# Two weight blocks loaded in halves of the contraction, halo V staged apart, and more of the output projection woven into attention

**Profiler page.** How to read it: one execution, slowest core, us unless ns; L and a number is a source line. 1 busy time by engine, 2 the same in 40 slices (tenths; PEclk the granted TensorE clock), 3 DMA queues, 4 the chain that set the end, 5 groups by cost and what they waited for, 6 DMA issues and landing times.

```text
span 2236.6 us, 31074 instructions; the slowest of 8 cores (2198.4 to 2236.6 us)
## 1 busy us (share of the span) xinstructions
PE 2081.5 (93%) x10688; PEld 1007.6 (45%) x10688; DVE 990.5 (44%) x2408; ACT 581.5 (26%) x990; POOL 117.9 (5%) x177
## 2 busy tenths in 40 slices
PE   6799789999999999999998687999999999999997
PEld 2344334445555444555554243444444444444443
DVE  0110006777787777878777653111113331111124
ACT  0220015545555545555555330000000000000002
POOL 4000000000000000000000000000000000000000
PEclk9999989999999999999999899999999999999999
DMA  9993955788977878887888749755547943333307
GB/s 152 170 151 58 169 95 101 122 133 136 138 130 134 134 125 125 140 136 127 133 132 148 123 80 166 136 94 94 95 76 128 175 79 75 71 72 72 71 21 298
DMA packets 407450, 269.29 MB, mean 120 GB/s; under 512 B 358272, under 2 KB 366592, under 8 KB 405248
## 3 DMA queue, kind: packets, MB, share of 16 engines
q0 software_dynamic: 49744, 162.11, 42.3%
q1 hardware_dynamic: 357552, 105.20, 26.7%
HBM read 324.24 MB, written 16.78 MB: 152 GB/s over the span
## 4 chain that ended last, share of the span: by engine, by line
PE 62%; DMA 16%; DVE 9%; issue 6%; another core or an unknown queue 4%; ACT 2%; DVEq 1%; SPq 0%; ACTq 0%; POOL 0%; POOLq 0%
PE PS L413 20%; PE PS L348 17%; DMA R<-R 12%; PE PS L267 9%; PE PS L250 8%; PE PS L322 4%; DVE PS L542 3%; DMA KV<-R 2%; DVE PS L539 2%; DMA R<-wo_r 1%; DVE R L557 1%; ACT R L473 1%; DVE PS L547 1%; PE PS L301 1%
## 5 line engine op out<-in xcount | busy, mean ns | idle before, releaser
L267 PE MATMUL PS<-XB,R 128*128 128x512 bf16 x2816 | 669.6, 381 | 1.7 <-ACT R L447 1.7
L413 PE MATMUL PS<-R,KV 128*128 128x512 bf16 x2048 | 460.9, 380 | 1.6 <-DVE XB L605 1.6
L348 PE MATMUL PS<-R,KV 128*128 128x512 bf16 x1840 | 399.2, 380 | 11.9 <-DMA R<-wo_r 11.9
L267 PEld LDWEIGHTS PS<-XB,R 128*128 128x128 bf16 x2816 | 266.9, 98 | 257.8 <-issue 7.2
L473 ACT ACTIVATE R<-PS,nmax 128x1152 bf16<-128x1152 f32 x256 | 311.9, 1218 | 246.2 <-DVE rcp L555 206.4
L250 PE MATMUL PS<-XB,R 128*128 128x512 bf16 x1280 | 289.6, 388 | 50.8 <-DMA R<-wquad 29.9
L413 PEld LDWEIGHTS PS<-R,KV 128*128 128x128 bf16 x2048 | 200.7, 98 | 244.3 <-issue 4.2
L348 PEld LDWEIGHTS PS<-R,KV 128*128 128x128 bf16 x1840 | 180.4, 98 | 230.4 <-issue 14.5
L250 PEld LDWEIGHTS PS<-XB,R 128*128 128x128 bf16 x1280 | 125.8, 99 | 214.2 <-issue 74.0
L547 DVE TENSOR_SCALAR_CACHE_REDUCE PS<-PS,nmid 128x256 f32<-128x256 f32 (+6 forms) x224 | 199.8, 892 | 44.1 <-DVE PS L542 44.1
L322 PE MATMUL PS<-R,KV 128*128 128x256 bf16 x1152 | 151.4, 278 | 66.0 <-DMA R<-R 49.9
(11 more groups left out here) (72 smaller groups left out, 1236.7 us busy)
## 6 DMA issues: line engine op xcount, KB each, us to landing
R<-wsl POOLq DMA_DIRECT2D x44, 1024.0 KB, 9.2
R<-wo_r POOLq DMA_DIRECT2D x32, 1024.0 KB, 16.8
R<-w_r POOLq DMA_DIRECT2D x32, 1024.0 KB, 14.3
R<-wquad POOLq DMA_DIRECT2D x16, 1024.0 KB, 44.0
y<-R SPq DMA_DIRECT2D x16, 1024.0 KB, 5.2
XB<-xt POOLq DMA_DIRECT2D x16, 512.0 KB, 35.7
XB<-xt POOLq DMA_DIRECT2D x4, 2048.0 KB, 24.8
XB<-xo POOLq DMA_DIRECT2D x8, 1024.0 KB, 26.2
```

The costliest lines, as they stand in the source:

```text
L267: mm = t.matmul(bank(6 + n % 2), slot_w(i, kc), XB[:, kc * 1024 + half * 512:kc * 1024 + half * 512 + 512], start=(kc == 0), stop=(kc == D ...
L348: mm = t.matmul(bank(bk), dview[:, kc, tt * 128:(tt + 1) * 128], wblk(ob % 2, kc, 0, 512), start=(kc == k0), stop=(kc == k1 - 1))
L413: mm = t.matmul(bank(m % 6), zst, wblk(ob % 2, kc, 0, 512), start=(kc == 0), stop=False)
```

**Timings so far.**

| what | us |
|---|---|
| three runs | 2227.68, 2221.79, 2218.98 |
| median | 2221.79 |
| profiled execution's own time | 2238.14 |
| its span, the slowest core (core 2) | 2236.6 |
| spans of the eight cores | 2198.4 to 2236.6 |
| TensorE matmul busy (PE) | 2081.5 (93% of the span) |
| VectorE busy (DVE) | 990.5 (44%) |
| ScalarE busy (ACT) | 581.5 (26%) |
| chain that ended last, PE's share | 62% |
| the same, DMA's share | 16% |

**Task.**

```python
q, k, v = x @ wq, x @ wk, x @ wv
q, k = _rope(q, pos), _rope(k, pos)
scores = einsum(q, k) * sm_scale          # allowed: j <= i and j > i - 1024
out = einsum(softmax(where(allowed, scores, neg)), v) @ wo
x = _layernorm(x + out)
h = x @ W.T + b + sel(x @ A[:r].T @ B[:, :r].T for r in (8, 16, 32, 64)) * routing_weights
y = _layernorm(x + h)
```

**Change tried.** Quads 0 and 1 are computed in two parts of the contraction. First quad 1 with the first half of x and of its weights (pieces 0 to 7); ScalarE copies the eight half sums to SBUF; then quad 0, whole; then quad 1's second half, and VectorE adds the half sums in PSUM before ScalarE copies the banks out. The loads are in that order; the table of the halo's rotary factors comes ahead of quad 1's last two chunks.
Halo V (quads 2 and 3) is copied to a place of its own for each of the 16 jobs (`vstage`, in the cells of the own K), so that these copies wait for no transpose. VectorE waits for the 16 transposes before the rope of quad 4.
Output block 0 has six tiles woven in from u=240 (10.5 matmuls a unit). Block 1's weights go to x's buffer, in four loads tied to units 245, 248, 251 and 254; the residual's first load waits for unit 242 and the second for unit 256, where both followed block 0's weights at once. Blocks 2 and 3 are loaded a block earlier.

```diff
-VT_AT = [np.cumsum([k == "v" and n % 2 == par for n, k in enumerate(KINDS)]).tolist() for par in range(2)]
+VHALO = [n for n in range(NQUADJ) if KINDS[n] == "v" and n < 32]
+VT_AT = [np.cumsum([k == "v" and n % 2 == par and n >= 32 for n, k in enumerate(KINDS)]).tolist()
+         for par in range(2)]
...
+def wo_upto(u):
+    return 0 if u <= 240 else ((u - 240) * 21) // 2
...
-WO0_ORDER = (4, 5, 6, 7, 0, 1, 2, 3)
-WO0_BANK = {4: 6, 5: 7, 6: 0, 7: 1, 0: 2, 1: 3, 2: 4, 3: 5}
+WO0_ORDER = (3, 4, 5, 0, 1, 2, 6, 7)
+
+
+def blk_of(o):
+    return 0 if o == 0 else (o + 1) % 2
+
+
+def wcount(o):
+    if blk_of(o):
+        return o // 2 + 1
+    return 3 if o == 0 else (o + 5) // 2
...
+        def vstage(n):
+            i = n - VHALO[0]
+            a = (i // 2 + 1) * SLOT + 1024 + (i % 2) * 512
+            return KV[:, a:a + 512]
+
+        def half_sum(b):
+            a = ((b // 2 + 1) * SLOT + 2048) // 2 + (b % 2) * 512
+            return KVf[:, a:a + 512]
+
+        def vsrc(n):
+            return vstage(n) if n in VHALO else raw(n)
...
         def part(t):
-            a = PART0 // 2 + t * 512
-            return Rf[:, a:a + 512]
+            a = t * 2048 + 512
+            return XBf[:, a:a + 512]
+
+        def wchunk(o, kc):
+            if o == 1:
+                a = (kc // 4) * D + 2048 + (kc % 4) * 512
+                return XB[:, a:a + 512]
+            return wblk(blk_of(o), kc, 0, 512)
...
+            def opening():
+                for c in range(8):
+                    t.wait_ge(s_q0[c], 32)
+                    for b in range(8):
+                        mm = quad_mms(1, b, 2 * c, 2 * c + 2, 0, 15)
+                        if c == 7:
+                            mm.then_inc(s_hp, 1)
+                for c in range(2):
+                    t.wait_ge(s_h[c], 16)
+                    for b in range(8):
+                        if c == 0:
+                            t.wait_ge(s_hs, b + 1)
+                        mm = quad_mms(0, b, 8 * c, 8 * c + 8, 0, 31)
+                    mm.then_inc(s_wf, 1)
+                for c in range(8, 16):
+                    t.wait_ge(s_q0[c], 32)
+                    for b in range(8):
+                        mm = quad_mms(0, b, 2 * c, 2 * c + 2, 0, 31)
+                        if c == 15:
+                            mm.then_inc(s_job, 1)
+                    if c == 11:
+                        mm.then_inc(s_wf, 1)
+                for c in range(2, 4):
+                    t.wait_ge(s_h[c], 16)
+                    for b in range(8):
+                        if c == 2:
+                            t.wait_ge(s_ev, b + 1)
+                        mm = quad_mms(1, b, 8 * c, 8 * c + 8, 16, 31)
+                        if c == 3:
+                            mm.then_inc(s_job, 1)
+                    if c == 2:
+                        mm.then_inc(s_wf, 3)
...
-            for q in range(5):
+            opening()
+            for q in range(2, 5):
                 quad(q)
...
-                        wo_partial((u - 240) * 7, (u - 240) * 7 + 5)
+                    w0, w1 = wo_upto(u), wo_upto(u + 1)
+                    wm = min(w1, w0 + 6)
+                    wo_partial(w0, wm)
...
+                    wo_partial(wm, w1)
...
+            def wo_mm(ob, tt, k0, k1, first=0, last=31):
                 for kc in range(k0, k1):
-                    mm = t.matmul(bank(bk), dview[:, kc, tt * 128:(tt + 1) * 128],
-                                  wblk(ob % 2, kc, 0, 512), start=(kc == k0), stop=(kc == k1 - 1))
-                    if tt == 7 and kc in (7, 15, 23):
+                    mm = t.matmul(bank(tt), dview[:, kc, tt * 128:(tt + 1) * 128],
+                                  wchunk(ob, kc), start=(kc == first), stop=(kc == last))
+                    if tt == 7 and ob > 0 and kc in (7, 15, 23):
                         mm.then_inc(s_wf, 1)
                 return mm
...
-            t.wait_ge(s_spd, 3)
-            wo_open(4, 6)
+            t.wait_ge(s_spd, 5)
+            wo_mm(0, 6, 0, 28)
             av(126)
-            t.wait_ge(s_spd, 4)
-            wo_open(5, 7)
+            t.wait_ge(s_spd, 6)
+            wo_mm(0, 7, 0, 28).then_inc(s_wf, 3)
             av(127)
             t.wait_ge(s_exp, NU)
-            wo_open(6, 0)
-            t.wait_ge(s_dcp, NP)
-            wo_close(4, 6)
-            wo_close(5, 7)
-            wo_close(6, 0)
-            wo_mm(0, 7, 1, 0, 32).then_inc(s_wj, 1)
-            for tt in range(4):
-                wo_mm(0, tt, WO0_BANK[tt], 28, 32).then_inc(s_wj, 1)
+            for tt in WO0_ORDER:
+                if tt == 3:
+                    t.wait_ge(s_dcp, NP - 1)
+                if tt == 2:
+                    t.wait_ge(s_dcp, NP)
+                wo_mm(0, tt, 28, 32, first=0 if tt > 5 else 28).then_inc(s_wj, 1)
+            for c in range(4):
+                t.wait_ge(s_w1x[c], 16)
...
                     if ob == 1:
-                        prev = [x for x in WO0_ORDER if WO0_BANK[x] == tt][0]
-                        t.wait_ge(s_wev, WO0_ORDER.index(prev) + 1)
+                        t.wait_ge(s_wev, WO0_ORDER.index(tt) + 1)
...
-                    if tt == 0:
+                    if tt == 0 and ob > 1:
                         for c in range(4):
-                            t.wait_ge(s_w[ob % 2][c], 16 * (3 + ob // 2))
-                    wo_mm(ob, tt, tt, 0, 32).then_inc(s_wj, 1)
+                            t.wait_ge(s_w[blk_of(ob)][c], 16 * wcount(ob))
...
@@ -432,9 +502,15 @@
             def evict(n):
                 kind = KINDS[n]
                 bk = n % 8 if n < NQUADJ else 6 + n % 2
-                a.wait_ge(s_job, n + 1)
+                if 8 <= n < 16:
+                    a.wait_ge(s_ha, n - 7)
+                else:
+                    a.wait_ge(s_job, n + 1)
+                if n in VHALO:
+                    a.activation(vstage(n), bank(bk), AF.Copy).then_inc(s_ev, 1)
+                    return
...
+            for b in range(8):
+                a.wait_ge(s_hp, b + 1)
+                a.activation(half_sum(b), bank(b), AF.Copy).then_inc(s_hs, 1)
...
+                for tt in range(6):
+                    if wo_upto(u) < 28 * (tt + 1) <= wo_upto(u + 1):
+                        spill(tt)
...
+            def add_half(b):
+                v.wait_ge(s_job, 9 + b)
+                v.wait_ge(s_hs, b + 1)
+                v.tensor_add(bank(b), bank(b), half_sum(b)).then_inc(s_ha, 1)
+
+            for n in range(8):
+                rope(n)
+            add_half(0)
+            for n in range(8, 16):
+                if n < 15:
+                    add_half(n - 7)
+                rope(n)
+            v.wait_ge(s_vh, 16 * len(VHALO))
+            for n in range(32, NQUADJ):
...
-                if ob == 0 and tt < 4:
+                if ob == 0 and tt < 6:
                     v.wait_ge(s_spd, tt + 1)
                     v.tensor_add(part(tt), bank(bk), part(tt)).then_inc(s_wa, 1)
-                    v.wait_ge(s_wa, tt + 1)
+                    v.wait_ge(s_wa, o + 1)
                     v.tensor_add(z, part(tt), z).then_inc(s_wev, 1)
                 else:
                     v.tensor_add(z, bank(bk), z).then_inc(s_wev, 1)
...
-            chunk_load(1, 0, wquad[1])
+            for c in range(8):
+                x_piece(c)
+                w_piece(1, c)
+            half_load(0)
+            half_load(1)
+            for c in range(8, 16):
+                x_piece(c)
+                w_piece(0, c)
             g_.dma_start(out=KV[:, 0:2048], in_=cs_h, max_dma_last_dim=8192).then_inc(s_cst, 16)
-            for c in range(1, 4):
-                chunk_load(1, c, wquad[1])
+            half_load(2)
+            half_load(3)
...
+            g_.wait_ge(s_sc, 242)
             res_load(0)
+            for c in range(4):
+                g_.wait_ge(s_sc, 245 + 3 * c)
+                g_.dma_start(out=XB[:, c * 8192:(c + 1) * 8192].rearrange("p (t c) -> p t c", c=D)[:, :, 2048:4096],
+                             in_=wo_r[1][:, c * SLOT:(c + 1) * SLOT].rearrange("p (t c) -> p t c", c=2048),
+                             max_dma_last_dim=8192).then_inc(s_w1x[c], 16)
+            g_.wait_ge(s_sc, NU)
             res_load(1)
             g_.wait_ge(s_av, NP)
             for c in range(4):
-                chunk_load(1, c, wo_r[1])
+                chunk_load(1, c, wo_r[2])
+            g_.dma_start(out=bb, in_=bb_l, max_dma_last_dim=8192).then_inc(s_lora, 16)
+            g_.dma_start(out=R[:, CA0:CA0 + DC * CAW], in_=ca_l, max_dma_last_dim=8192).then_inc(s_lora, 16)
+            for c in range(4):
+                ob_chunk_used(0, c)
+                chunk_load(0, c, wo_r[3])
+            g_.wait_ge(s_wev, 8)
             res_load(2)
-            g_.dma_start(out=bb, in_=bb_l, max_dma_last_dim=8192).then_inc(s_lora, 16)
-            g_.wait_ge(s_wev, 8)
-            g_.dma_start(out=R[:, CA0:CA0 + DC * CAW], in_=ca_l, max_dma_last_dim=8192).then_inc(s_lora, 16)
```

(103 more changed lines are left out.)

**Effect.** The kernel now needs 1.5% less time.

The changed kernel takes 0.9852 of the time of the kernel before, 95% interval 0.9814 to 0.989: about 2189 us in place of 2221.79 us, 33 us less. (Three of its five executions had one die at a lower granted clock and are left out; the two others took 2179.57 and 2201.95 us.) The profiled execution took 2179.57 us, 59 us less than the profiled one of before; that one (2238.14 us) was 10 us longer than the longest other run of its kernel, and this one is the shorter of two, so the profiles show more gain than the times.

The account below looks back on a forecast made before the run. TensorE was taken to set the end, so its idle time is what can go: 8 + 20 + 12 + 5 + 5 - 3 = 47 us, less some for the slowest core, giving 2178 us, range 2160 to 2198.

Parts of the forecast that it names:

- Loading quads 0 and 1 in halves: Opening: quad 1 ends at some 140 us instead of about 150, as early pieces feed more matmuls; 8 us off.
- Own V staging: Opening, quad 4: the 18.2 us wait for ScalarE's V copies goes, plus about 2 us of lower clock; 20 us.
- if x's second load then arrives in time: Opening: the condition set on the 20 us gain from own V staging.
- The clock's share: Opening: about 2 us of lower clock behind the V copies' wait, counted in the 20 us.
- The output projection: Weights' wait 12 us, woven matmuls filling idle time 5, transpose wait of P 5, less 3 for block 1's loads.
- The wait for block 1's weights: Output projection: the 11.9 us wait goes, as the weights come during attention; counted as 12 us.
- The waits for the exponential: Output projection: 56 more woven matmuls first fill TensorE's idle time, where these waits are 6.7 us; about 5 us.
- The transposes of P: Output projection: moving loads apart takes 5 us off a 12.8 us wait; block 1's loads beside transposes cost 3 us.
- The sum, 47 us: Whole kernel: 8 + 20 + 12 + 5 + 5 - 3 = 47 us off.
- The allowance for the slowest core: Whole kernel: "less some for the slowest core", taken off the 47 us to reach about 2178 us.
- The feared other end: Block 1's loads delay P's transposes each unit and x's second load is late: about 2235 us; chance of slower 0.03.

**Why the prediction was right, and where it was not.**

The main cause of the measured 1.5%: a good part of TensorE's idle time in two places, and of the lower clock around it, is gone. In the medians of the eight cores, waits for the first loads fell from 28.8 to 19.6 us, waits for ScalarE's copies of V and behind quad 4 from 21.9 to 2.5 us, and waits in the tail for the exponential, the weights and the additions from 19.5 to 6.5 us. With each part alone, the two halves of the contraction brought the first filler matmul (the work behind quad 4) from 340.4 to 327.5 us and the whole to 0.990 of the time; own V staging brought it to 322.6 us (core median) and 0.993; the woven output projection shortened the stretch from the last filler matmul to output block 1 from 116.0 to 100.6 us, and gave 0.994. On the middle core these add up: 13 + 18 us in the opening, 36 us with both. In time they would be 2.3%, where the full change gave 1.5%; the intervals of these ratios (0.2 to 0.4% to either side) leave that difference at the edge of the noise. What the record shows beside it is the slowest core. On three of eight cores TensorE waited again behind quad 4, 18 to 25 us in one execution and 19 to 36.5 us in another, for VectorE, which waits for all 16 transposes of halo V; each time these three were the slowest cores, and the slowest core sets the time. With half of x's second load left out that wait was 2 to 4 us on all cores, and the kernel took 0.978 of the time.

- Loading quads 0 and 1 in halves, forecast 8 us: 13 us at the first filler matmul with the halves alone. Quad 1 was forecast to end at 140 us and ended at 135.69 us; from 51 us on TensorE waited for no load: each chunk was in before its turn, where the forecast had the last chunk come late and its 14 us of matmuls behind it. With the halves alone TensorE waited 21.1 us for loads, 28.8 us before (medians), which is the 8 us, and the opening's matmuls were busy 286.1 us in place of 289.5, which the forecast left out. The step was right and its size too small.
- Own V staging, forecast 20 us (18.2 us of wait and 2 us of lower clock) "if x's second load then arrives in time": x's load did arrive in time, and quad 4 ran without a hole. The clock's share was nearer 6 us: with this part alone the opening's matmuls were busy 283.4 us, 289.5 us before. The step that failed is this one: it looked for the danger in x arriving late, and put at nothing VectorE's wait for all 16 transposes of V and what x's load does to them. Beside that load a transpose took up to 40.6 us to land, 2.4 us on an idle queue. Five cores gained the full amount, three nothing or little. With half of x's second load left out, all eight cores reached the filler by 307.2 us, and the kernel took 2183.81 us where the changed kernel took 2203.56 us on the same chip. The load makes the transposes late on every core; why only three of eight then wait is not shown.
- The output projection, forecast 12 + 5 + 5 - 3 = 19 us: 17 us in the core median (116.0 to 99.4 us), 15 us with this part alone. The sizes inside differ. The wait for block 1's weights, 12 us in the forecast, was the slowest core's, the longest of eight (5.4 to 11.9 us, median 9.0), and 2.4 us for VectorE came in its place. The waits for the exponential fell from 10.5 to 4.1 us, as the woven matmuls filled idle time (19.51 and 18.78 of 20 us busy, 16.29 before). The transposes of P, forecast 5 - 3 us, gave 2 us (10.0 to 8.1 us).
- The sum, 47 us, "less some for the slowest core": the middle core gained 53 us in the two places between the profiles, and its whole span 45 us between the executions on the other chip (2217.8 to 2172.4 us, means), so the sum was about right for it, partly by luck, as too much for one term made up for too little for another. The allowance for the slowest core was about 3 us. On that chip the slowest core lay 15 us behind the middle one before and 28 us after the change (13 us with half of x's load left out), so about 14 us should have been allowed. That is why 2178 us was forecast and about 2189 us measured, inside the range.
- The feared other end, block 1's loads delaying the transposes of P at each unit and x late besides, did not come. Those loads run beside the last units, in the tail, and there the longest wait for a transpose of P fell on seven cores (to 2.6 to 4.9 us, from 8.6 to 12.8 us before). On one core, the slowest, it was 16.1 us, so the mechanism may be there; no run takes the loads away to tell. x was not late.

The Trainium skill, page "DMA: Bandwidth & Descriptors", section "Queues, rings and completion order", says that each DMA engine takes the queues it has work for in turn, packet by packet. The trace agrees, in its own count of packets, with 660 of one queue beside 661 of the other in 15 us.

**What to carry to other kernels.**

A buffer that ends one wait may hand it to whoever needs the buffer's contents next: follow the consumer, and ask what its transfer runs beside. Small-packet transfers next to a long load with large packets slow down many times over (2.4 us to landing became 39 us here), so place what depends on them behind the load's end, or thin the load. On eight cores a saving counts only as far as every core gets it: read the waits of all cores, not of the slowest alone.

**What the runs showed of the hardware.**

Two DMA queues with work shared the engines by packets, not by bytes: 660 and 661 packets in 15 us, 1019 and 1024 in 25 us, while the shares were 97.3% and 9.0%, and 96.7% and 8.5%. A transpose of 544 packets of 240 bytes then needs by estimate about 12 us (544 packets at 661 in 15 us), against 2.4 us to landing on a quiet queue. The transposes' rate went with the size of the packets beside them. In the kernel before, core 2, 1262 to 1265 us, the load beside P's transposes (the residual's, by the order of issue) has packets of about 1000 bytes:

```profile
q0 software_dynamic: 475, 0.47, 93.0%
q1 hardware_dynamic: 477, 0.11, 33.5%
```

Again one for one, but 159 packets a us for the transposes there, where beside packets of 3900 bytes they got 44.
